# GpSimd normalises the attention output and adds probabilities in two chains; ScalarE makes the first batch's norms

### What is the reference?

```
h = tok_embed_conv_relu(x)                       # (2, 1024, 128)
n = layernorm(h)
attn = softmax((n Wq)(n Wk)^T / 8) (n Wv)        # 8 heads
h = h + attn Wo^T + n
# feed-forward block on f = layernorm(h):
normed = layernorm(f) * g + b
xa = normed attn_w^T + attn_b + f
y = gelu(xa fc1[e]^T + fc1_b[e]) fc2[e]^T + fc2_b[e]   # e fixed by position
out = h + gelu(y next_w^T + next_b)
```

### Which lines change?

VectorE no longer normalises. GpSimd multiplies the whole attention output of a step (128x1024) by `inv_sb` in one operation, in the second half of the next step, ahead of the addition of key chunk 6 (ahead of chunk 4 in the last step). GpSimd's running sum becomes two: even chunks into `sums`, odd chunks into `odd_sum`, each addition waiting for the last one of its own chain, and a join of both at the end of each half; a half has six additions and a join where it had seven additions (in the last half four and a join where it had five). In the last step the first batch's norms are made by ScalarE as `rstd * x + shift`, eight operations of 128x128 at the end of part 2 and eight at the end of part 3, where VectorE made them with subtract and multiply; VectorE makes `rstd` and `shift = -mean * rstd`. The second batch's norms stay as they were.

```diff
@@ -73,8 +73,6 @@
...
 UNFILLED = ((0, 2, 0), (STEPS - 1, 4, 0), (STEPS - 1, 4, 1))
-PIECES = 4
-PIECE = S // PIECES
@@ -92,25 +90,12 @@
...
-def norm_items(s, part):
-    items = []
-    if part in (6, 7) and 0 < s < STEPS - 1:
-        items.append(("norm", s - 1, part - 6))
-    if part in (0, 1) and s > 1:
-        items.append(("norm", s - 2, part + 2))
-    if (s, part) == (STEPS - 1, 6):
-        items += [("norm", s - 1, i) for i in range(PIECES)]
-    return items
 def part_items(s, part):
...
     beside = beside_values(s, part)
-    items += norm_items(s, part)
     items += beside
@@ -120,8 +105,8 @@
...
         items += [("o", s, 0)] * (s + 1 < STEPS) + [("inv", s - 1)] * (s > 0)
-    if s == STEPS - 1 and part in (1, 2):
-        items.append(("norms", 2 - part))
+    if s == STEPS - 1 and part in (1, 2, 3):
+        items.append(("norms", part))
     return items
@@ -133,7 +118,7 @@
...
-NO_SLOT = ("join", "hidden", "pv", "o", "inv", "norms", "norm", "fill")
+NO_SLOT = ("join", "hidden", "pv", "o", "inv", "norms", "fill")
@@ -170,9 +155,14 @@
...
-def adds_done(s, kc):
-    return s // 2 * (KCH - 1) + max(kc, 1)
+def tile_added(s, kc):
+    return s // 2 * (KCH - 1) + (kc - 1 if kc > 1 else kc + 1)
+def sums_made(s, half):
+    return s // 2 * (KCH - 1) + (KCH - 3 if (s, half) == (STEPS - 1, 1) else KCH - 1)
@@ -208,6 +198,7 @@
+        shift = sb("shift", [128, 2, KCH])
@@ -222,6 +213,7 @@
+            odd_sum = sb("odd_sum", [128, 2, BANK], F32, att)
@@ -315,6 +307,7 @@
+        shifted = sem("shifted")
@@ -372,7 +365,7 @@
...
                 if s > 0:
-                    sp.wait_ge(normalised, PIECES * s)
+                    sp.wait_ge(normalised, s)
                 for h in range(2):
@@ -548,7 +541,7 @@
...
                 if kind == "wo":
-                    pe.wait_ge(normalised, PIECES * PAIRS)
+                    pe.wait_ge(normalised, PAIRS)
                     pe.wait_ge(wo_loaded, 16)
@@ -594,7 +587,7 @@
...
                 for half in range(2):
-                    pe.wait_ge(summed[s % 2][half], adds_done(s, KCH - 1))
+                    pe.wait_ge(summed[s % 2][half], sums_made(s, half))
                 for half in range(2):
@@ -605,10 +598,8 @@
...
                 parts = [sums[s % 2][half]]
-                if half == 0:
-                    pe.wait_ge(summed[s % 2][half], adds_done(s, KCH - 1))
-                else:
-                    pe.wait_ge(summed[s % 2][half], adds_done(s, KCH - 3))
+                pe.wait_ge(summed[s % 2][half], sums_made(s, half))
+                if half == 1:
                     pe.wait_ge(joined, 1)
@@ -696,7 +687,7 @@
...
             pe.wait_ge(*release(ALL_ITEMS[-2]))
-            pe.wait_ge(normalised, PIECES * (STEPS - 1))
+            pe.wait_ge(normalised, STEPS - 1)
             late_wo(0)
@@ -766,7 +757,7 @@
...
                         before = (u - TILES) // UNITS
-                        act.wait_ge(summed[before % 2][1 - half], adds_done(before, kc))
+                        act.wait_ge(summed[before % 2][1 - half], tile_added(before, kc))
                     act.activation(probs[u % TILES][:, :, :].rearrange("p h n -> p (h n)"), slot[:, :],
@@ -796,6 +787,12 @@
...
                                bias=eps_squared[:, 0:1]).then_inc(ln_std, 1)
+            def early_norms(which, dst, done):
+                for j in range(KCH):
+                    act.activation(dst[:, j, :], residual[:, j, :], ACT.Identity, bias=shift[:, which, j:j + 1],
+                                   scale=rstd[:, which, j:j + 1]).then_inc(done, 1)
@@ -846,6 +843,11 @@
...
                         ln_sqrt(0)
+                    elif item == ("norms", 2):
+                        act.wait_ge(shifted, 2)
+                        early_norms(1, normed2, n2_made)
+                    elif item == ("norms", 3):
+                        early_norms(0, h1n, n1_made)
                     if n is not None:
@@ -876,7 +878,7 @@
...
-            act.wait_ge(summed[(STEPS - 1) % 2][1], adds_done(STEPS - 1, 1))
+            act.wait_ge(summed[(STEPS - 1) % 2][1], tile_added(STEPS - 1, 1))
             gelu_hidden(0)
@@ -1009,26 +1011,23 @@
...
-            def norms(b, first, second):
-                if first:
-                    dve.wait_ge(ln_std, 2 * (b + 1))
-                    dve.reciprocal(rstd[:, :, :], std[:, :, :]).then_inc(ln_rstd, 1)
-                    dve.wait_ge(ln_rstd, b + 1)
-                    if b == 1:
-                        dve.wait_ge(xa_made, 2)
-                for which, dst, done in [(1, normed2, n2_made)] * first + [(0, h1n, n1_made)] * second:
-                    for j in range(KCH):
-                        dve.tensor_scalar(dst[:, j, :], residual[:, b * KCH + j, :], mv[:, j, 0:1], rstd[:, which, j:j + 1],
-                                          ALU.subtract, ALU.mult).then_inc(done, 1)
-            def normalise(s, piece):
-                cols = slice(piece * PIECE, (piece + 1) * PIECE)
-                dve.wait_ge(inv_loaded, s * 32 + 32)
-                dve.tensor_tensor(attn_out[:, s, cols], attn_out[:, s, cols], inv_sb[:, cols], ALU.mult).then_inc(normalised, 1)
+            def ln_inverse(b):
+                dve.wait_ge(ln_std, 2 * (b + 1))
+                dve.reciprocal(rstd[:, :, :], std[:, :, :]).then_inc(ln_rstd, 1)
+                dve.wait_ge(ln_rstd, b + 1)
+            def ln_shift():
+                for which in range(2):
+                    dve.scalar_tensor_tensor(shift[:, which, :], mv[:, :, 0], -1.0, rstd[:, which, :],
+                                             ALU.mult, ALU.mult).then_inc(shifted, 1)
+            def late_norms(which, dst, done):
+                for j in range(KCH):
+                    dve.tensor_scalar(dst[:, j, :], residual[:, KCH + j, :], mv[:, j, 0:1], rstd[:, which, j:j + 1],
+                                      ALU.subtract, ALU.mult).then_inc(done, 1)
@@ -1036,10 +1035,9 @@
...
                         join_last_pair()
-                    elif item[0] == "norm":
-                        normalise(item[1], item[2])
-                    elif item[0] == "norms":
-                        norms(0, item[1] == 1, item[1] == 0)
+                    elif item == ("norms", 1):
+                        ln_inverse(0)
+                        ln_shift()
                     elif n is not None:
@@ -1090,9 +1088,11 @@
...
             late_add_and_stats(1)
-            norms(1, True, False)
+            ln_inverse(1)
+            dve.wait_ge(xa_made, 2)
+            late_norms(1, normed2, n2_made)
             y_bias(1)
-            norms(1, False, True)
+            late_norms(0, h1n, n1_made)
             z_bias(1)
@@ -1145,20 +1145,39 @@
...
-                before = probs[0] if kc == 1 else sums[s % 2][half]
+                even = sums[s % 2][half]
+                chain = odd_sum if kc % 2 else even
+                own = summed[s % 2][half]
                 pool.wait_ge(exped, unit(s, kc, half) + 1)
-                if kc == 1 and s > 1:
+                if kc == 2 and s > 1:
                     pool.wait_ge(den_copied, s - 1)
-                if kc > 1:
-                    pool.wait_ge(summed[s % 2][half], adds_done(s, kc) - 1)
-                pool.tensor_tensor(sums[s % 2][half][:, :, :], before[:, :, :], probs[kc][:, :, :],
-                                   ALU.add).then_inc(summed[s % 2][half], 1)
+                elif kc == 3 and s + half > 0:
+                    before = (s, 0) if half else (s - 1, 1)
+                    pool.wait_ge(summed[before[0] % 2][before[1]], sums_made(*before))
+                elif kc > 3:
+                    pool.wait_ge(own, tile_added(s, kc - 2))
+                first = probs[kc - 2] if kc < 4 else chain
+                pool.tensor_tensor(chain[:, :, :], first[:, :, :], probs[kc][:, :, :], ALU.add).then_inc(own, 1)
+            def join_chains(s, half):
+                even, own = sums[s % 2][half], summed[s % 2][half]
+                pool.wait_ge(own, sums_made(s, half) - 1)
+                pool.tensor_tensor(even[:, :, :], even[:, :, :], odd_sum[:, :, :], ALU.add).then_inc(own, 1)
+            def normalise(s):
+                pool.wait_ge(inv_loaded, s * 32 + 32)
+                pool.tensor_tensor(attn_out[:, s, :], attn_out[:, s, :], inv_sb[:, :], ALU.mult).then_inc(normalised, 1)
...
                     last_half = (s, half) == (STEPS - 1, 1)
-                    for kc in range(1, KCH - 2 if last_half else KCH):
+                    for kc in range(2, KCH - 2 if last_half else KCH):
+                        if half == 1 and s > 0 and kc == (4 if last_half else 6):
+                            normalise(s - 1)
                         add(s, kc, half)
+                    join_chains(s, half)
...
             for d in range(DUOS - 1):
```

### Where does the old version spend its time?

How to read it: one execution, slowest core, us unless ns; L and a number is a source line. 1 busy time by engine, 2 the same in 40 slices (tenths; PEclk the granted TensorE clock), 3 DMA queues, 4 the chain that set the end, 5 groups by cost and what they waited for, 6 DMA issues and landing times.

```text
span 426.0 us, 6530 instructions
## 1 busy us (share of the span) xinstructions
PE 400.8 (94%) x2518; PEld 237.4 (56%) x2518; DVE 282.2 (66%) x346; ACT 249.3 (59%) x331; POOL 279.0 (65%) x138
## 2 busy tenths in 40 slices
PE   8998999999999999998999899999999849999996
PEld 7865454545454445454545545445448425469995
DVE  1898755565796588568957875796585994444422
ACT  1466657576757647575657475757652724534763
POOL 3080498979968995999599959977994674700011
PEclk9999999999999999999999999999999979999999
DMA  7001010101210220031022401240322014000001
GB/s 236 2 1 31 20 47 6 51 0 52 52 49 3 93 52 7 9 93 51 1 52 50 150 0 53 51 150 1 84 54 114 0 52 148 2 1 15 14 25 51
DMA packets 28507, 20.49 MB, mean 48 GB/s; under 512 B 21276, under 2 KB 23708, under 8 KB 28476
## 3 DMA queue, kind: packets, MB, share of 16 engines
q1 hardware_dynamic: 27900, 19.09, 16.3%
q10 hardware_dynamic: 576, 0.98, 0.7%
HBM read 18.77 MB, written 1.17 MB: 47 GB/s over the span
## 4 chain that ended last, share of the span: by engine, by line
PE 66%; DVE 26%; DMA 4%; ACT 2%; SPq 1%; issue 1%; DVEq 0%; ACTq 0%
PE slot L578 18%; PE acc_o L590 18%; DVE half_maxes L959 10%; DVE attn_out L1031 9%; PE slot L516 8%; PE slot L525 3%; PE acc_o L648 3%; PE slot L637 3%; DVE normed L1024 2%; PE acc_o L483 2%; PE slot L504 2%; DMA residual<-in_x 2%; PE slot L601 1%; ACT slot L822 1%; DVE k_rest L954 1%; DMA max_plane<-rows_scratch 1%
## 5 line engine op out<-in xcount | busy, mean ns | idle before, releaser
L1154 POOL TENSOR_TENSOR sums<-sums,probs 128x1024 f32<-128x1024 f32 x94 | 224.2, 2385 | 56.8 <-ACT probs L770 45.6
L959 DVE TENSOR_REDUCE half_maxes<-slot 128x2 f32<-128x1024 f32 x128 | 155.9, 1222 | 80.6 <-PE slot L516 80.6
L770 ACT ACTIVATE probs<-slot 128x1024 f32<-128x1024 f32 x128 | 124.6, 1024 | 95.0 <-PE slot L578 95.0
L590 PE MATMUL acc_o<-probs,v_all 128*64 128x512 f32 x512 | 124.7, 609 | 0.0
L516 PE MATMUL slot<-k_round,q_round 64*128 64x512 f32 x256 | 58.5, 460 | 9.0 <-DVE half_maxes L959 8.7
L590 PEld LDWEIGHTS acc_o<-probs,v_all 128*64 128x64 f32 x512 | 31.5, 137 | 59.9 <-issue 40.4
L516 PEld LDWEIGHTS slot<-k_round,q_round 64*128 64x128 f32 x256 | 23.6, 183 | 69.3 <-issue 46.3
L1031 DVE TENSOR_TENSOR attn_out<-attn_out,inv_sb 128x256 f32<-128x256 f32 x28 | 53.9, 1932 | 6.1 <-DMA inv_sb<-inv_scratch 6.1
L578 PE MATMUL slot<-q_round,k_round 64*128 64x512 f32 x256 | 52.1, 403 | 2.6 <-ACT slot L822 1.7
L1154 POOL TENSOR_TENSOR sums<-probs 128x1024 f32<-128x1024 f32 x16 | 38.3, 2392 | 22.2 <-ACT probs L770 22.2
L578 PE MATMUL slot<-q_round,k_rest 64*128 64x512 f32 x256 | 50.4, 389 | 0.0
(11 more groups left out here) (108 smaller groups left out, 378.6 us busy)
## 6 DMA issues: line engine op xcount, KB each, us to landing
max_plane<-rows_scratch SPq DMA_DIRECT2D x16, 512.0 KB, 3.7
inv_sb<-inv_scratch SPq DMA_DIRECT2D x14, 256.0 KB, 3.9
max_rows_of<-maxes SPq DMA_DIRECT2D x128, 0.5 KB, 2.0
v_all<-in_fc SPq DMA_DIRECT2D x4, 512.0 KB, 5.5
fc_late<-in_fc SPq DMA_DIRECT2D x4, 512.0 KB, 5.3
residual<-in_x SPq DMA_DIRECT2D x2, 512.0 KB, 6.0
out_h<-probs SPq DMA_DIRECT2D x8, 128.0 KB, 1.8
v_all<-in_w ACTq DMA_DIRECT2D x3, 256.0 KB, 7.5
```

Source lines behind the costliest of these rows:

```text
L590: last = pe.matmul(acc_o[head_rows(h), cols], v_all[:, s, kc, head_rows(h)], probs[unit(s, kc, half) % TILES][:, h, :], start=(kc == 0), s ...
L770: act.activation(probs[u % TILES][:, :, :].rearrange("p h n -> p (h n)"), slot[:, :], ACT.Exp, scale=SCALE).then_inc(exped, 1)
L959: dve.reduce_max(half_maxes[:, :, qc, keys], slot[:, :].rearrange("p (h n) -> p h n", h=2), AX.X).then_inc(maxed, 1)
L1154: pool.tensor_tensor(sums[s % 2][half][:, :, :], before[:, :, :], probs[kc][:, :, :], ALU.add).then_inc(summed[s % 2][half], 1)
```

### How long did it take before?

| | us |
|---|---|
| timed runs, median (lowest to highest) | 429.06 (428.35 to 430.16) |
| profiled execution: its own time, its span | 427.83, 426.0 |
| TensorE (PE) busy | 400.8 (94%) |
| VectorE (DVE) busy | 282.2 (66%) |
| ScalarE (ACT) busy | 249.3 (59%) |
| GpSimd (POOL) busy | 279.0 (65%) |
| VectorE, normalising pieces (L1031), 28, mean 1932 ns | 53.9 |
| GpSimd, additions of probabilities (L1154), 110 | 262.5 |
| ScalarE, GELU of 128x128 (L861), 64, mean 383 ns | 17.4 |

### What did the forecast say?

The prediction took TensorE to bound the kernel (400.8 of 426.0 us busy) and summed 7.5 + 4.3 + 1.0 - 1.0 = 11.8 us saved, so 417.3 us, range 413.5 to 422.0.

### Faster or slower?

Change in run time: -4.8%.

The changed kernel takes 408.74 us (407.64 to 409.30) against 429.11 us (428.35 to 430.16), a ratio of 0.952 with a 95% interval of 0.949 to 0.955: 20.4 us less.

What follows compares the result with a forecast made beforehand.

Steps and rivals of the forecast that it cites:

- what the steady steps give back: Steady steps: with VectorE's normalising pieces gone, 7.5 of the 8.7 us TensorE waited for row maxima is recovered.
- The norms in the last step: Last step, wait of the transposes (5.8 us): with norms on ScalarE, about 1.5 us stays and 4.3 us is saved.
- The clock: Last step, behind the transposes' wait: eight value matmuls at lower granted clock take 2.85 us, later about 1.9; 1 us saved.
- The charge for ScalarE's extra work: Last step: the norms on ScalarE delay later exponentials; 1 us charged against the gain.
- the wait that stays: Last step: ScalarE's norms start behind the exponentials, so about 1.5 us of the transposes' 5.8 us wait stays.
- The strongest danger: GpSimd falls behind; last join and ScalarE's extra operations hold up TensorE in the last step: about 432 us; slower 0.03.

### Why was the prediction right in direction and too small?

**The main cause.** VectorE's multiplications by the inverse denominators were long because they waited for GpSimd: 1932 ns on average for 128x256, against 410 and 412 ns for the two of 28 that began with GpSimd idle. Each of the other 26 began while an addition ran on GpSimd and ended 0.28 to 0.29 us after that addition. Those waits held back the row maxima, and with them the slots of TensorE, which bounds the kernel. With the multiplication replaced by a one-operand maximum over the same columns at the same places, 0.41 us each, the kernel took 412.07 us; with it moved whole to GpSimd and nothing else changed, 412.79 us; the kernel before took 429. So moving the normalisation alone gives 16.2 us, of the 20.2 us that the changed kernel (with its additions in one chain) gave beside it on the same chip. It is not the mere presence of an operation between two maxima, and not its size: cut to a quarter of the columns, the multiplications still took 1670 ns on average and the kernel 426.2 us, in one execution.

The Trainium skill, page "SBUF — State Buffer", section "Who interferes with whom", says that a VectorE instruction with two SBUF inputs contends with a GpSimd instruction that reads SBUF, and that a reduction never does on this chip; by its section "Summary: rules for kernel authors" the second of two such instructions to issue blocks until the first finishes. By that rule each piece ends just after the running addition, whatever its width, and the traces agree: 0.28 us after it with 256 columns, 0.08 us after it with 64, and the reduction stayed at 0.41 us. `q_rest`, which VectorE writes to SBUF from one operand in SBUF and one in PSUM, was not held up either: in the steady steps it took 1.21 us before, where GpSimd stood idle beside it, and 1.23 us after, with an addition running all through.

**The step that failed: what the steady steps give back.** The prediction took the time that TensorE's matmuls had waited for row maxima, 8.7 us, as all that was there, and counted 7.5 of it. The row did fall by 7.4 us, to 1.3, and yet 12.3 us were saved up to the last step's projection: 8.3 us of idle time, of which other rows than this one had 0.9, and 4.0 us that had been booked as busy. A wait row holds only the time in which no matmul was running. Matmuls that follow each other overlap in the records; a stall also takes that overlap away, and this is booked as busy time. Three steady steps show it: 120.14 us long with 115.90 busy before, 113.08 us with 113.08 busy after, for the same matmuls. The 7.06 us saved are 4.24 idle and 2.82 "busy": the idle time alone would have given 60% of it. In these steps nine pairs of scores for the row maxima came late, by 4.9 us together; the row lists six stalls of 3.7 us. One stall in the timeline of the kernel before (start, us; the wait in brackets):

```profile
226.72 0.39 PE L578 MATMUL slot<-max_rows_of,minus_rows 64*128 64x512 f32 x2
...
226.94 0.39 PE L516 MATMUL slot<-k_round,q_round 64*128 64x512 f32 x2
...
234.97 0.39 PE L578 MATMUL slot<-max_rows_of,minus_rows 64*128 64x512 f32 x2
...
236.26 0.51 PE L516 MATMUL slot<-k_round,q_round 64*128 64x512 f32 x2 [0.90 <-DVE half_maxes L959]
```

Undisturbed, the pair for the row maxima starts 0.22 us behind the last pair of scores; here it starts 1.29 us behind. The stall cost 1.07 us, and the row says 0.90. A second one five microseconds on says 0.36 and cost 0.55. The better measure stood in the same profile: in the timeline the time from one part's first scores to the next part's was 4.13 us without a piece (229.13 to 233.26) and 5.31 us with one (233.26 to 238.57), and the weight loads had waited 18.2 us for the same maxima.

**The norms in the last step: right in size, shared in cause.** The forecast was 4.3 us off the wait of the transposes; it fell from 5.8 to 1.1 us, 4.7. ScalarE's eight norms took 3.18 us (2.8 was estimated). What the forecast had put down to the norms alone was shared, though: with only the normalisation moved, this wait fell to 3.0 us, because a 2.5 us piece had also stood ahead of the inverse deviations. With only the norms moved the kernel took 423.58 us, 5.4 us less.

**The clock: right in kind, too small.** One microsecond was forecast; 1.8 came back in the profiled execution, since the transposes themselves (1.94 to 1.09 us) ran in the stretch of lower granted clock too, not only the eight value matmuls behind them (2.85 to 1.87 us). Before, after TensorE had waited 5.8 us, the granted clock was 0.50 over the transposes, the lower of its two levels (1.2 GHz), and 0.66 over the value matmuls; after, with a wait of 1.1 us, it was 1.00. Each move by itself did not bring it back: with only the normalisation moved TensorE waited 3.0 us, the transposes still ran at 0.50 and the eight value matmuls took 3.61 us; with only the norms moved it waited 1.9 us, the transposes ran at 1.00, and the value matmuls took 3.57 us at 0.53.

**The charge for ScalarE's extra work: not there.** One microsecond was set against the gain for later exponentials. What the norms cost TensorE is the 1.1 us that the transposes wait, for an exponential that stands directly behind the first eight norms on ScalarE; the forecast had counted this apart, as 1.5 us of the wait that stays. From the transposes on, the chain of waits runs on TensorE alone through the rest of attention, so no later exponential held it up.

**The strongest danger did not come.** GpSimd was to fall behind. In three steady steps it is busy 106.01 of 113.08 us, and no wait row of another engine names it there. The last join delays nothing: the last denominators' matmuls start 18.8 us earlier, like all behind them. The two chains take the spacing of most additions from 2.53 to about 2.34 us, and it doesn't matter: with one chain the changed kernel took 408.77 us, with two 408.74.

So the missing 7 us in the spans (18.8 saved, 11.8 forecast) are 4.8 (12.3 for 7.5) in the steps, 0.4 at the norms, 0.8 of clock and 1.0 that was charged and not spent. The median moved by another 1.6 us, which is the distance of the profiled runs from their medians.

### What carries over to other kernels?

Price a stall of TensorE by the distance of equal matmuls with and without it, not by its idle row: with overlapping matmuls a stall also hides in busy time, here two fifths of it in the steady steps. When a VectorE operation on two SBUF operands is far longer than its size asks for (0.2 us of work, 2 us in the row) and GpSimd is busy beside it, shrinking it gives little; move it to GpSimd itself or to ScalarE, or give it one operand. Check the room of the receiving engine by its operations per step (15 of about 2.4 to 2.5 us in 37.7 us fitted), and leave out restructuring that only makes an engine off the path faster.

### What did the runs show of the hardware?

VectorE's wait for GpSimd didn't depend on the size of its operation: multiplications of 256 columns had a median of 2144 ns, of 64 columns 2018 ns, and with only the norms moved to ScalarE `shift`, 8 elements a partition, took 2345 ns when it began inside an addition and 154 ns behind it. In the kernel after its two operations still take 1.85 us together beside GpSimd's additions, the last such wait ahead of the norms:

```profile
324.02 1.85 DVE L1023 SCALAR_TENSOR_TENSOR shift<-mv,rstd 128x8 f32<-128x8 f32 x2
```

It held the subtract-and-multiply of the norms as well, which reads one tensor and two columns of scalars: eight of 128x128 took 10.37 us beside the additions (four of them 2.36 to 2.45 us, each ending 0.08 us after an addition, and four 0.33 us), and the next eight, with GpSimd idle, 2.13 us. GpSimd's own additions hardly showed the contention: `sums<-sums,probs` took 2385 ns on average before and 2388 after. The longest of before, 2.54 us, began while one of VectorE's multiplications was running with more behind it, and so did one of 2.55 us in the kernel with only the norms moved.

```profile
338.70 10.37 DVE L1024 TENSOR_SCALAR normed<-residual,mv,rstd 128x128 f32<-128x128 f32 x8
348.99 2.13 DVE L1024 TENSOR_SCALAR h1n<-residual,mv,rstd 128x128 f32<-128x128 f32 x8
```

On GpSimd, additions that each need the one before start 2.53 us apart on average (75 cases), and additions of two alternating chains 2.30 to 2.36 us apart, at about equal length of one (2.37 to 2.40 us); the join, which needs the addition right before it, starts 2.49 us behind it.
